# High and low parts of the experts' rows side by side: the combine's high weights multiplied with both as 512 columns

**Profiler page.** One profiled execution on the slowest core, in us unless ns is written; L12 is line 12 of the kernel. 1 busy time (PEld: TensorE's weight loads), 2 busy tenths in 40 slices (PEclk: granted clock), 3 DMA queues, 4 the chain that ended last, 5 costly groups with the idle time before them and its releaser, 6 DMA issues. The chain is left out here.

```text
span 995.8 us, 22647 instructions
## 1 busy us (share of the span) xinstructions
PE 927.5 (93%) x8222; PEld 787.5 (79%) x8222; DVE 712.2 (72%) x1047; ACT 502.6 (50%) x817; POOL 530.8 (53%) x430
## 2 busy tenths in 40 slices
PE   4989999999997767799999999999999989999997
PEld 3778888888885455588888888888888649999997
DVE  1357767666674499899999999999998854444442
ACT  1155555555553244466766676667665252333331
POOL 2254222222222076789999999999998352100010
PEclk9899999999999677899999999999999999999999
DMA  8301111111110042132233223322335995667660
GB/s 295 121 27 43 42 41 41 41 40 39 40 39 30 25 96 63 47 96 81 77 83 95 78 68 91 95 73 71 95 85 212 363 415 204 213 225 241 218 186 17
DMA packets 97907, 110.89 MB, mean 111 GB/s; under 512 B 12180, under 2 KB 89012, under 8 KB 91716
## 3 DMA queue, kind: packets, MB, share of 16 engines
q1 hardware_dynamic: 95908, 105.46, 34.1%
q0 software_dynamic: 1376, 3.70, 1.0%
q10 hardware_dynamic: 576, 1.11, 0.3%
HBM read 72.04 MB, written 38.21 MB: 111 GB/s over the span
## 5 line engine op out<-in xcount | busy, mean ns | idle before, releaser
L1223 PE MATMUL slots_p_sum<-slots_x,slots_disp 128*128 128x256 f32 (+1 forms) x928 | 206.9, 380 | 2.2 <-DVE xacc L932 2.2
L1223 PEld LDWEIGHTS slots_p_sum<-slots_x,slots_disp 128*128 128x128 f32 (+1 forms) x928 | 173.4, 190 | 26.9 <-issue 4.2
L1028 POOL TENSOR_TENSOR slots_comb<-slots_comb,slots_cmax 128x1024 f32<-128x1024 f32 (+1 forms) x58 | 111.7, 1944 | 11.3 <-DVE slots_cmax L907 10.3
L1039 POOL TENSOR_TENSOR slots_comb<-slots_comb,slots_csum 128x2048 f32<-128x2048 f32 (+1 forms) x29 | 104.9, 3618 | 19.3 <-DVE slots_csum L861 19.3
L1250 PE MATMUL slots_logits<-phi_hi,slots_xt_hi 128*128 128x512 f32 (+1 forms) x232 | 84.3, 447 | 19.7 <-DVE slots_xt_lo L887 19.7
L1033 POOL TENSOR_TENSOR slots_disp<-slots_disp,slots_dsum 128x2048 f32<-128x2048 f32 (+1 forms) x28 | 102.1, 3645 | 0.0
L1067 POOL DMA_DIRECT2D out<-slots_o x29 | 15.9, 548 | 149.1 <-DVE slots_o L969 149.1
L398 POOL TENSOR_TENSOR attend_stack<-attend_rope_a,attend_rope_b 113x256 f32<-113x256 f32 x64 | 45.3, 729 | 79.7 <-DVE attend_rope_b L353 79.7
L875 DVE TENSOR_TENSOR slots_disp<-slots_logits,slots_dmax 128x512 f32<-128x512 f32 (+1 forms) x116 | 80.1, 691 | 4.2
L1080 ACT ACTIVATE slots_ct<-slots_p_turn 128x512 f32<-128x512 f32 (+1 forms) x116 | 63.9, 577 | 31.2 <-PE slots_p_turn L1211 31.2
L1250 PE MATMUL slots_logits<-phi_lo,slots_xt_hi 128*128 128x512 f32 (+1 forms) x232 | 77.6, 418 | 0.0
(11 more groups left out here) (133 smaller groups left out, 2016.9 us busy)
## 6 DMA issues: line engine op xcount, KB each, us to landing
combine_t<-slots_ct SPq DMA_DIRECT2D x224, 128.0 KB, 2.4
slots_comb<-combine_t SPq DMA_DIRECT2D x14, 1024.0 KB, 5.4
slots_ct<-combine_t SPq DMA_DIRECT2D x14, 1024.0 KB, 5.9
expert_w<-wexp SPq DMA_DIRECT2D x8, 1024.0 KB, 10.0
slots_disp<-wexp SPq DMA_DIRECT2D x8, 1024.0 KB, 14.5
h<-attend_h_out SPq DMA_DIRECT2D x32, 113.0 KB
slots_h_t<-h SPq DMA_DIRECT2D x28, 128.0 KB, 2.3
slots_x<-h SPq DMA_DIRECT2D x28, 128.0 KB, 2.1
```

The source lines that it names most:

```text
L1028: nc.gpsimd.tensor_tensor(m, m, cmax[0:rows, shalf(i)].unsqueeze(2).broadcast_to([rows, SLOTS // 2, EXPERTS]), ALU.subtract).then_inc(csub ...
L1039: nc.gpsimd.tensor_tensor(m, m, csum[0:rows, 1].unsqueeze(2).broadcast_to([rows, SLOTS, EXPERTS]), ALU.mult).then_inc(comb_ok, 1)
L1223: last = nc.tensor.matmul(p_sum[u % 2][:, i, :], disp[d][0:rows].rearrange("p n s -> p (n s)")[:, 128 * e:128 * e + 128], x[d][0:rows], st ...
```

**Timings so far.**

| | before |
|---|---|
| median of 3 runs (lowest to highest) | 997.22 us (996.27 to 998.07) |
| profiled execution | 997.48 us |
| its span, first to last instruction | 995.8 us |
| instructions in the span | 22647 |
| TensorE matmul busy | 927.5 us (93%), 8222 instructions |
| VectorE busy | 712.2 us (72%) |
| ScalarE busy | 502.6 us (50%) |
| GpSimd busy | 530.8 us (53%) |
| mean granted TensorE clock | 0.968 |

**Reference program.**

```python
logits = (jnp.einsum('tzd,ed->tze', x, phi_w) + phi_b).reshape(t, z, n, p)
D = jax.nn.softmax(logits, axis=3)
C = jax.nn.softmax(logits, axis=2)
X_tilde = jnp.einsum('tznp,tzd->npd', D, x)
X_tilde = jnp.clip(X_tilde, -33000.0, 65000.0)
...                                     # layernorm of X_tilde, then tanh
Y_tilde = jnp.einsum('npd,ndH->npH', X_tilde, expert_w) + expert_b[:, None, :]
Y = jnp.einsum('tznp,npH->tzH', C, Y_tilde)
...
h = h + Y
```

**Patch.** The two parts of the experts' rows move into one tile, `y_parts`, of 128 x 16 x 2 x 256: for each block the 256 high numbers and behind them the 256 low ones. So that they still lie over the memory of the sums and the bias block by block, these two become one tile `sums_bias` of the same shape; every access to the sums of two blocks, which was one run of 512 numbers, is now two runs of 256 with 256 numbers of bias between them, and each bias DMA writes 16 runs of 1 KB per partition where it wrote one of 16 KB.

The accumulator `p_o` takes all 512 columns of its bank. A product of `hi` with block e streams the 512 columns of `y_parts[:, e]`: the left half collects `hi` x high, the right half `hi` x low. The products of `lo` with the high part go into the left half as before, 256 columns each. The order is: 15 wide products, 16 narrow ones, the last wide one. VectorE's finish has two additions in place of one: left half plus residual into `o`, a wait for that, and right half plus `o` into `o`.

```diff
     with ExitStack() as sums:
-        xacc = sums.enter_context(nc.sbuf_tensor("xacc", [128, EB, C], F32))
-        eb = sums.enter_context(nc.sbuf_tensor("expert_bias", [128, EB, C], F32))
-    y_hi, y_lo = [sb(f"y_{part}", [128, EB, C], F32R) for part in ("hi", "lo")]
+        sums_bias = sums.enter_context(nc.sbuf_tensor("sums_bias", [128, EB, 2, C], F32))
+    xacc, eb = sums_bias[:, :, 0], sums_bias[:, :, 1]
+    y_parts = sb("y_parts", [128, EB, 2, C], F32R)
+    y_hi, y_lo = y_parts[:, :, 0], y_parts[:, :, 1]
...
-    p_o = [p_turn[i][:].rearrange("p b c -> p (b c)")[:, 0:C] for i in range(2)]
+    p_o = [p_turn[i][:].rearrange("p b c -> p (b c)") for i in range(2)]
...
-            nc.vector.tensor_tensor(o[c % 2][0:rows], p_o[c % 2][0:rows], h_res[c][0:rows], ALU.add).then_inc(o_ok, 1)
+            nc.vector.tensor_tensor(o[c % 2][0:rows], p_o[c % 2][0:rows, 0:C], h_res[c][0:rows], ALU.add).then_inc(half_ok, 1)
+            dve.wait_ge(half_ok, val(n + 1))
+            nc.vector.tensor_tensor(o[c % 2][0:rows], p_o[c % 2][0:rows, C:2 * C], o[c % 2][0:rows], ALU.add).then_inc(o_ok, 1)
...
             wait_for(pe, o_ok, n - 1)
-            k = 0
-            for a, part, ready in ((hi, y_hi, y_hi_ok), (hi, y_lo, y_lo_ok), (lo, y_hi, y_hi_ok)):
-                for e in range(EB):
-                    if static(n) and n == 0:
-                        pe.wait_ge(ready, e + 1)
-                    last = nc.tensor.matmul(p_o[c % 2][0:rows], a[c % 2][:, e, 0:rows], part[:, e, :],
-                                            start=k == 0, stop=k == 3 * EB - 1)
-                    k += 1
+
+            def high_product(e):
+                if static(n) and n == 0:
+                    pe.wait_ge(y_hi_ok, e + 1)
+                    pe.wait_ge(y_lo_ok, e + 1)
+                return nc.tensor.matmul(p_o[c % 2][0:rows], hi[c % 2][:, e, 0:rows],
+                                        y_parts[:, e].rearrange("p i c -> p (i c)"), start=e == 0, stop=e == EB - 1)
+
+            for e in range(EB - 1):
+                high_product(e)
+            if static(n) and n == 0:
+                pe.wait_ge(y_hi_ok, EB)
+            for e in range(EB):
+                nc.tensor.matmul(p_o[c % 2][0:rows, 0:C], lo[c % 2][:, e, 0:rows], y_hi[:, e, :], start=False, stop=False)
+            last = high_product(EB - 1)
             last.then_inc(mm_ok, 1)
```

More of the change, by code:

```diff
@@ L669, in slots @@
     w_ld, res_ld = [sem(f"w_ld{i}") for i in range(COMBINE_RING)], [sem(f"res_ld{i}") for i in range(COMBINE_RING)]
-    hi_ok, lo_ok, mm_ok, o_ok = sem("hi_ok"), sem("lo_ok"), sem("mm_ok"), sem("o_ok")
+    hi_ok, lo_ok, mm_ok, half_ok, o_ok = sem("hi_ok"), sem("lo_ok"), sem("mm_ok"), sem("half_ok"), sem("o_ok")
     st = [sem("st0"), sem("st1")]
```

**Predicted.** TensorE's unbroken product stream was taken to bound the combine. Wide products -3.6 us and the second addition's tail +0.43 gave -3.2 us, other terms nothing: 997.22 to 994.0, rounded to 994.1 us, range 991.0 to 997.0 (forecast's own 993.0 to 995.2).

**Outcome.** Change in run time: -0.49%.

The changed kernel takes 991.94 us (median of 6 runs, 990.75 to 993.09); the kernel before takes 997.14 us in the six runs beside it (996.27 to 998.17). The ratio is 0.9951, with a 95% interval of 0.9941 to 0.9962: 0.4 to 0.6% faster. The profiled execution took 992.12 us, 5.36 us less than the one of before (997.48 us).

The account below looks back on a forecast made before the run.

Parts of the forecast that it names:

- the first rival: Combine: the whole 13.5 ns is a cost per instruction, so 226.8 ns per wide product and 991.4 us; chance 15%.
- The bound: Combine, 823.3 to 984.8 us: it lasts as long as TensorE's 1344 back-to-back products, 161.48 us.
- The wide products: Combine's 512-column products: 232.5 ns each against 240.3 for two narrow ones, full tile 5.642 us, -3.6 us in all.
- The second rival: Combine: pace goes by columns, 0.469 ns each, so 240.3 ns per wide product, nothing saved, 997.7 us; chance 10%.
- The hint that was given for the difference: Logits' 232.5 ns, measured with VectorE and GpSimd 96 and 98% busy: if crowding costs TensorE, truth lies nearer 226.8.
- The rule on the gap: TensorE's matmuls N / 2.4 + 2.5 ns apart: a tile saves 40 ns, all 1.2 us, 996.5 us; forecast followed the rows.
- The second addition: VectorE's finish: about 0.44 us more per tile, hidden in 1.52 us idle time, uncovered after the last tile, +0.43 us.
- The start of the combine: First tile: low parts ready before the wide products need them, the last with 2.0 us to spare; cost nothing.
- The sums in two runs: Slot loop: GpSimd's addition and VectorE's clip cost nothing extra; upper bound for the additions 3.4 us.
- the third rival: Slot loop: GpSimd's addition in two runs makes it the limit, +3.4 us, 997.4 us; chance 4%.
- The bias DMAs: Loads issued at 360.23 us, now 2048 runs of 1 KB: cost nothing, the tile load behind them lands before 377.
- The fourth rival: Bias DMAs in 1 KB runs take 36.8 us, the tile load behind lands near 399 us, total 1014 us; chance 5%.

**Why the prediction was right, and where not.**

The direction and the range (991.0 to 997.0) held, and faster had been given a chance of 0.72. The forecast of 994.1 us was 2.2 us too high, outside its own range of 993.0 to 995.2; the first rival, 991.4 us, was nearer to the 991.94 measured, and the stated range held because it had been drawn down to that rival.

**The bound.** That the combine lasts as long as TensorE's stream held: it is unbroken and at the same clock after the change.

**The wide products: the term that was mis-sized.** "I take 232.5, the only 512-column stream at full pace in the trace" was the step. A wide product took 228.5 ns. From the first product to the short tile the combine took 155.98 us (822.97 to 978.95) in place of 161.37 (823.26 to 984.63), so the full tiles gave 5.4 us, where 3.49 were forecast; the short tile gave the 0.1 that it was given. The mechanism was the one weighed: where a narrow product has 13.5 ns beyond its columns, a settled wide one has nearly the same (226.7 - 213.3 = 13.4). The second rival, a pace by columns, fell with the wide products themselves, at 228.5 ns where it had 240.3. The hint that was given for the difference, "if that crowding costs TensorE anything", found no support: idle work on the neighbours left the pace at the full clock alone. What the runs put in its place is only in part known: the logits stand in short rows behind transposes, and such rows begin slowly; why they do not settle is open.

**The rule on the gap.** The Trainium skill's rule ("TensorE: Matmul & The Clock Gate", section "Back-to-back issue gap") would have had 1.2 us saved and 996.5 us as the time. The page gives it for isolated matmuls, and it does not hold for this stream, in which each product loads its own weights: 119.4 and 228.5 ns stand against its 109.2 and 215.8, and a product that falls away is worth 5.4 us / 448 = 12 ns, not 2.5.

**The second addition.** Forecast: hidden in each tile, 0.43 us at the end. VectorE in one tile after the change, beside the earlier trace rows:

```profile
878.95 0.42 DVE L970 TENSOR_TENSOR slots_o<-slots_p_turn,slots_x 128x256 f32<-128x256 f32 x1 [1.32 <-PE slots_p_turn L1340]
879.41 0.42 DVE L972 TENSOR_TENSOR slots_o<-slots_p_turn,slots_o 128x256 f32<-128x256 f32 x1
880.90 2.29 DVE L977 TENSOR_TENSOR slots_lo<-slots_ct,slots_hi 128x2048 fp32r<-128x2048 f32 x1 [1.07 <-ACT slots_hi L1161]
```

The idle time ahead of the low weights fell from 1.52 to 1.07 us, as it should with an addition in it, and the end of the kernel has 0.44 us more.

**The start of the combine.** TensorE's timeline of the first tile:

```profile
822.97 3.70 PE L1340 MATMUL slots_p_turn<-slots_y_parts,slots_hi 128*128 128x512 f32 x15
826.50 2.08 PE L1348 MATMUL slots_p_turn<-slots_y_parts,slots_lo 128*128 128x256 f32 x16
828.42 3.82 PE L1340 MATMUL slots_p_turn<-slots_y_parts,slots_hi 128*128 128x512 f32 x16
```

No row has a wait: the last wide product of the first tile starts at 828.42, when the last narrow one is through, as reckoned (828.7).

**The sums in two runs.** GpSimd's addition and VectorE's clip after the change, beside the earlier trace rows, the first from the groups between 440 and 760 us, the second from the instructions on the tile:

```profile
L1006 POOL TENSOR_TENSOR sums_bias<-sums_bias,slots_part_sum 128x512 f32<-128x512 f32 x45 | 57.3, 1274 | 0.0
```

```profile
L935 DVE TENSOR_SCALAR sums_bias<-sums_bias x8: 426/427/3401, 772.7 to 805.7; 128x512 f32<-128x512 f32 x8
```

1274 against 1273 ns and 427 against 427: two runs cost nothing here, and the third rival did not come.

**The bias DMAs.** Their time to landing, least, median and most:

```profile
DMA to landing us min/median/max: 4.5/7.6/10.5
```

7.6 us against 7.7, with 1919 packets more on the page (99826 against 97907), about the 2048 runs in place of 128. VectorE takes up the tile that was loaded behind them at 376.67 us, where it did at 377.41. The fourth rival did not come.

**What to carry to other kernels.**

Two products that share their weights and sum up apart can be one product of twice the columns: the columns cost the same, and a matmul's own share (here 12 to 13 ns of 120) falls away once; price it by the distance between starts in the stretch itself, not by the profile's durations. Splitting has two prices here: a product of 512 columns in two of 256 cost 12 ns more (5.76 against 5.57 us for 16), one of 256 in two of 128 cost 100 ns more (3.52 against 1.91 us for 16), as each then meets the 110 ns that 128 columns of weights take. What was added to drain the wider accumulator was free where VectorE had idle time ahead of what TensorE waits for; at the end of the kernel it was paid in full.

**What was not expected of the hardware.**

A row of equal products does not run at one pace. With 128 columns of weights, products of 512 columns begin at 224 to 236 ns and settle at 226.7, behind products of 256 columns after five, behind transposes or products of 128 columns after ten; with 32 columns of weights they do not settle in a row of 15. GpSimd's additions beside VectorE's subtraction of 2048 numbers stretch that from 2.29 to 6.30 us in the row shown, and to 5.6 us or more in 13 of 29 tiles. And the same instructions ahead of the combine ended anywhere from 820.9 us (the layout alone) to 824.6 us (the kernel without reads of the accumulator) in single profiled executions, while a tile of the combine repeats to 0.01 us: a change of a few us is read from its own stretch, not from one total.
